# Values of the first four key tiles get two homes, and narrow score tiles of two or four heads share a PSUM bank and one exponential

**Profile.** One profiled execution on the slowest core, in us unless ns is written; L12 is line 12 of the kernel. 1 busy time (PEld: TensorE's weight loads), 2 busy tenths in 40 slices (PEclk: granted clock), 3 DMA queues, 4 the chain that ended last, 5 costly groups with the idle time before them and its releaser, 6 DMA issues.

```text
span 941.0 us, 14055 instructions
## 1 busy us (share of the span) xinstructions
PE 902.3 (96%) x4784; PEld 445.1 (47%) x4784; DVE 691.2 (73%) x1896; ACT 464.5 (49%) x1019; POOL 214.2 (23%) x347
## 2 busy tenths in 40 slices
PE   5999999999999999999999999999999999999996
PEld 3444344335544654446444464435544465334645
DVE  4579989787897878688879786767887775772441
ACT  2345462665555265645563336554662537666221
POOL 3542421100321122121231142111141123111302
PEclk9999999999999999999999999999998999999998
DMA  8981613111210003562120034430220001000000
GB/s 243 320 252 40 211 38 112 35 51 53 63 34 2 1 24 107 172 225 53 51 69 2 0 121 126 137 100 3 63 84 2 1 2 46 2 2 1 12 11 22
DMA packets 72702, 68.07 MB, mean 72 GB/s; under 512 B 9012, under 2 KB 72116, under 8 KB 72628
## 3 DMA queue, kind: packets, MB, share of 16 engines
q1 hardware_dynamic: 72086, 66.65, 23.1%
q10 hardware_dynamic: 544, 0.52, 0.2%
HBM read 37.40 MB, written 29.36 MB: 71 GB/s over the span
## 4 chain that ended last, share of the span: by engine, by line
PE 81%; DVE 11%; ACT 3%; issue 2%; DMA 1%; SPq 1%; POOL 0%; POOLq 0%; DVEq 0%; ACTq 0%
PE psum_X L1352 23%; PE psum_V L1319 13%; PE psum_X L1366 11%; PE psum_X L1300 11%; PE psum_X L1272 11%; DVE row_max L1030 5%; PE psum_X L1332 3%; PE psum_X L1227 2%; PE psum_X L1195 1%; ACT probs L954 1%; DMA wug<-w_up_t 1%; PE psum_X L1243 1%; DVE xr L1137 1%; PE psum_X L1205 1%; DVE psum_X L1036 1%
## 5 line engine op out<-in xcount | busy, mean ns | idle before, releaser
L954 ACT ACTIVATE probs<-psum_X 128x512 f32<-128x512 f32 (+3 forms) x768 | 328.6, 498 | 225.5 <-PE psum_X L1300 215.0
L1352 PE MATMUL psum_X<-late,wug 128*128 128x512 f32 x512 | 256.8, 600 | 1.5 <-ACT late L968 1.1
L1036 DVE CUSTOM_DVE_ANT_0 psum_X<-psum_X,mask 128x128 f32<-128x128 f32 (+3 forms) x384 | 183.7, 504 | 55.2 <-PE psum_X L1272 53.9
L1272 PE MATMUL psum_X<-k_stack,q_stack 96*128 96x512 bf16 (+3 forms) x768 | 217.6, 328 | 5.3 <-DVE row_max L1036 1.4
L1300 PE MATMUL psum_X<-q_stack,k_stack 99*128 99x512 bf16 (+3 forms) x768 | 211.3, 328 | 4.1 <-ACT probs L954 0.8
L874 POOL TENSOR_SCALAR_AFFINE_SELECT probs<-probs 128x512 f32<-128x512 f32 x128 | 82.1, 643 | 416.9 <-ACT probs L954 416.6
L1319 PE MATMUL psum_V<-probs,v_ones 128*32 128x512 f32 (+3 forms) x1536 | 146.7, 500 | 2.3 <-POOL probs L874 1.8
L1033 DVE TENSOR_REDUCE row_max<-psum_X 128x1 f32<-128x512 f32 x192 | 131.2, 683 | 23.7 <-PE psum_X L1272 22.7
L1272 PEld LDWEIGHTS psum_X<-k_stack,q_stack 96*128 96x128 bf16 x768 | 70.9, 98 | 126.7 <-issue 73.5
L1366 PE MATMUL psum_X<-wd,hT 128*128 128x256 f32 x512 | 126.3, 381 | 2.3 <-DVE hT L1161 2.3
L1300 PEld LDWEIGHTS psum_X<-q_stack,k_stack 99*128 99x128 bf16 x768 | 70.8, 97 | 121.7 <-issue 50.3
(11 more groups left out here) (92 smaller groups left out, 648.2 us busy)
## 6 DMA issues: line engine op xcount, KB each, us to landing
k_stack<-k_scratch SPq DMA_DIRECT2D x30, 384.0 KB, 4.3
q_stack<-q_scratch SPq DMA_DIRECT2D x24, 384.0 KB, 5.0
q_scratch<-parts SPq DMA_DIRECT2D x16, 384.0 KB, 2.9
k_scratch<-parts SPq DMA_DIRECT2D x16, 384.0 KB, 3.1
xr<-x SPq DMA_DIRECT2D x8, 512.0 KB, 3.8
q_scratch<-parts SPq DMA_DIRECT2D x16, 256.0 KB, 2.9
k_scratch<-parts SPq DMA_DIRECT2D x16, 256.0 KB, 3.2
out<-xr SPq DMA_DIRECT2D x16, 256.0 KB, 2.1
```

The lines of the kernel that those rows point to most:

```text
L954: nc.scalar.activation(probs[:, slot, h, columns], src[:, columns], ACT.Exp, scale=DH ** -0.5)\
L1036: nc.vector.tensor_tensor_reduce(src[:, 0:keys], src[:, 0:keys], mask[:, CH - keys:CH], 1.0, MASKED, ALU.add, ALU.max, row_max[:, i % 2, c ...
L1272: last = nc.tensor.matmul(dst[:, keys * i:keys * (i + 1)], q_stack[0:KS, a, head + i, P * qt - CH * a:P * (qt + 1) - CH * a], k_stack[0:KS ...
L1352: last = nc.tensor.matmul(psum[bank][:], wug[:, c, j0:j0 + P], x2T[:, c, :], start=(c == 0), stop=(c == DT - 1))
```

**Starting point.**

| | before |
|---|---|
| median of 3 runs | 942.58 us (940.89 to 944.27) |
| profiled execution | 942.72 us |
| its span | 941.0 us |
| PE busy | 902.3 us, 96% of the span |
| DVE busy | 691.2 us, 73% |
| ACT busy | 464.5 us, 49% |
| POOL busy | 214.2 us, 23% |
| mean granted TensorE clock | 0.991 of full speed |

**Reference program.**

```python
def attention(x, W_DQ, W_UQ, W_DKV, W_UK, W_UV, W_O, b_O):        # x is already normalised
    q = (x @ W_DQ.T) @ W_UQ.T
    c_kv = x @ W_DKV.T
    k, v = c_kv @ W_UK.T, c_kv @ W_UV.T                            # 16 heads of 16
    scores = einsum("bhqd,bhkd->bhqk", q, k) / 4
    attn = softmax(where(causal, scores, -inf), axis=-1)
    return einsum("bhqk,bhkd->bhqd", attn, v) @ W_O.T + b_O

def ffn(x, ...):                                                   # x is already normalised
    x = fwht(x * SU_ug) / 64
    x = silu(x @ W_gate.T * scale_gate) * (x @ W_up.T * scale_up)
    return fwht(x * SU_dp) / 64 @ W_down.T * scale_dp

x = x + layernorm(attention(layernorm(x)))
x = x + layernorm(ffn(layernorm(x)))
```

**Patch.**

`v_ones` grows from eight tiles to twelve. In batches 1 and 3 the values of key tiles 0 to 3 are written to tiles 8 to 11, in batches 0 and 2 to tiles 0 to 3; key tiles 4 to 7 keep their one home. So the copy of a batch's first values waits for the products of the batch two before, not of the one before.

For a tile with 256 queries two heads, and for one with 128 queries four heads, are now written side by side into one bank; one exponential reads the bank and writes all of them. The matmuls are as many and as large as before; their bank is handed to ScalarE when the last of them is done. The scheduler's due windows, slacks and the cap on "st" banks change too.

```diff
-    "values": [(-0.031, 0.261), (0.001, 0.051)],
+    "values": [(-0.031, 0.261), (0.031, 0.081)],
...
-    "scores": [(0.013, 0.283), (0.400, 1.000)],
-    "context": [(0.008, 0.411), (0.631, 1.204)],
-    "ffn": [(0.466, 0.960), (1.069, 1.438)],
+    "scores": [(0.004, 0.274), (0.400, 1.000)],
+    "context": [(0.008, 0.411), (0.457, 1.030)],
+    "ffn": [(0.466, 0.939), (1.060, 1.438)],
...
-SLACK = {"PE": 35.0, "ACT": 205.0, "DVE": 51.0, "Pool": 328.0, "SP": 1152.0}
+SLACK = {"PE": 28.0, "ACT": 256.0, "DVE": 51.0, "Pool": 328.0, "SP": 1152.0}
...
-CAPS = {"sa": 2, "st": 4, "gu": 5}
+CAPS = {"sa": 2, "st": 3, "gu": 5}
...
(AT_ENDS: nine of its windows for batches 0 and 3 move, among them context, ffn and values of batch 0, project, scores and values of batch 3)
...
+def heads_shared(a, kt):
+    return CH // (CH * (a + 1) - first_query(a, kt))
+
+def last_scores(a, kt):
+    return kt, QUAD - heads_shared(a, kt)
...
+def home_of_values(b, t):
+    return TT + t if t < TC and b % 2 else t
...
-        put("scores", b, a, [("st", b, a, quad, kt, h) for quad in range(QUADS) for kt in KEY_TILES[a] for h in range(QUAD)])
+        put("scores", b, a, [("st", b, a, quad, kt, h) for quad in range(QUADS) for kt in KEY_TILES[a]
+                              for h in range(0, QUAD, heads_shared(a, kt))])
...
-        v_ones = sb("v_ones", [P, TT, H * VW + 16])
+        v_ones = sb("v_ones", [P, TT + TC, H * VW + 16])
...
                 if kind == "v copy":
-                    if b:
-                        act.wait_ge(products, products_of(b - 1, NCH - 1, QUADS - 1, t + 1))
-                    elif (a, i) == (0, 0):
+                    user, home = b - 1 if a else b - 2, home_of_values(b, t)
+                    if user >= 0:
+                        act.wait_ge(products, products_of(user, NCH - 1, QUADS - 1, t + 1))
+                    elif (b, a, i) == (0, 0, 0):
                         act.wait_ge(pads_ready, 1)
-                    dst = v_ones[:, t:t + 2, 0:H * VW].rearrange("p t (h w) -> p t h w", w=VW)
+                    dst = v_ones[:, home:home + 2, 0:H * VW].rearrange("p t (h w) -> p t h w", w=VW)
...
                 if kind == "exp":
-                    nc.scalar.activation(probs[:, slot, h, columns], src[:, columns], ACT.Exp, scale=DH ** -0.5)\
+                    heads = heads_shared(a, kt)
+                    scores = src[:, 0:heads * (CH - columns.start)].rearrange("p (h n) -> p h n", h=heads)
+                    nc.scalar.activation(probs[:, slot, h:h + heads, columns], scores, ACT.Exp, scale=DH ** -0.5)\
                       .then_inc(psum_taken[bank], 1)
...
                 if kind == "st":
-                    nc.tensor.matmul(dst[:, columns], k_stack[0:KM, head, P * kt:P * (kt + 1)],
-                                     q_stack[0:KM, a, head, columns], start=True, stop=True).then_inc(psum_filled[bank], 1)
+                    width = CH - columns.start
+                    for i in range(heads_shared(a, kt)):
+                        last = nc.tensor.matmul(dst[:, width * i:width * (i + 1)], k_stack[0:KM, head + i, P * kt:P * (kt + 1)],
+                                                q_stack[0:KM, a, head + i, columns], start=True, stop=True)
+                    last.then_inc(psum_filled[bank], 1)
...
                 if kind == "pv":
-                            last = nc.tensor.matmul(psum[bank][32 * h:32 * (h + 1), columns], v_ones[:, kt, col:col + 32],
+                            last = nc.tensor.matmul(psum[bank][32 * h:32 * (h + 1), columns], v_ones[:, home_of_values(b, kt), col:col + 32],
```

More of the change, by code:

```diff
@@ L66 @@
 AT_ENDS = {
-    ("context", 0, 0): (0.063, 0.532), ("ffn", 0, 0): (0.280, 1.167), ("project", 0, 0): (-0.091, -0.071),
+    ("context", 0, 0): (0.265, 0.734), ("ffn", 0, 0): (0.280, 1.167), ("project", 0, 0): (-0.091, -0.071),
     ("scores", 0, 0): (0.177, 0.243), ("values", 0, 0): (0.577, 0.597), ("context", 0, 1): (0.449, 1.039),
[L69 to L74, removed]
+    ("ffn", 0, 1): (1.015, 1.488), ("project", 0, 1): (-0.179, 0.026), ("scores", 0, 1): (0.398, 0.999),
+    ("values", 0, 1): (-0.077, 0.000), ("project", 1, 0): (-0.808, -0.488), ("project", 1, 1): (-0.456, -0.391),
+    ("context", 3, 0): (-0.140, 0.102), ("ffn", 3, 0): (0.388, 1.461), ("project", 3, 0): (-0.695, -0.565),
+    ("scores", 3, 0): (0.070, 0.277), ("values", 3, 0): (0.097, 0.209), ("context", 3, 1): (0.385, 0.921),
+    ("ffn", 3, 1): (0.975, 1.408), ("project", 3, 1): (-0.487, -0.350), ("scores", 3, 1): (0.348, 0.948),
+    ("values", 3, 1): (0.200, 0.410),
 }
@@ L163, in took @@
     if kind == "st":
-        return (CH * (op[2] + 1) - first_query(op[2], op[4])) / 2.4 + 4
+        return heads_shared(op[2], op[4]) * ((CH * (op[2] + 1) - first_query(op[2], op[4])) / 2.4 + 4)
     if kind == "exp":
-        return (CH * (op[2] + 1) - first_query(op[2], op[4])) / 1.2 + 67
+        return heads_shared(op[2], op[4]) * (CH * (op[2] + 1) - first_query(op[2], op[4])) / 1.2 + 67
     if kind == "pv":
@@ L275, in follows @@
         stored = [("store", b, a, 0, dt, part) for dt in {quad // DT for quad in quads} for part in range(3)]
-        return stored + ([("st", b - 1, a, quads[-1], KEY_TILES[a][-1], QUAD - 1)] if b else [])
+        return stored + ([("st", b - 1, a, quads[-1]) + last_scores(a, KEY_TILES[a][-1])] if b else [])
     if kind == "k first":
@@ L280, in follows @@
         stored = [("store", b, a, 1, rest[2] // DT, part) for part in range(3)]
-        return stored + [("st", b - 1, NCH - 1, rest[2], KEY_TILES[NCH - 1][-1], QUAD - 1)]
+        return stored + [("st", b - 1, NCH - 1, rest[2]) + last_scores(NCH - 1, KEY_TILES[NCH - 1][-1])]
     if kind == "v":
@@ L284, in follows @@
     if kind == "v copy":
-        last = [("pv", b - 1, NCH - 1, QUADS - 1, pair_of(NCH - 1, TC * a + 2 * rest[2] + 1))] if b else []
+        user = b - 1 if a else b - 2
+        last = [("pv", user, NCH - 1, QUADS - 1, pair_of(NCH - 1, TC * a + 2 * rest[2] + 1))] if user >= 0 else []
         return [("v",) + rest] + last
@@ L305, in follows @@
     if kind == "mask":
-        return [("exp",) + rest + (QUAD - 1,)]
+        return [("exp",) + rest[:3] + last_scores(a, rest[3])]
     if kind == "pv":
         kts = PAIRS[a][rest[3]]
-        needed = [("mask", b, a, rest[2], kt) if kt >= TC * a else ("exp", b, a, rest[2], kt, QUAD - 1) for kt in kts]
+        needed = [("mask", b, a, rest[2], kt) if kt >= TC * a else ("exp", b, a, rest[2]) + last_scores(a, kt) for kt in kts]
         n = QUADS * a + rest[2] - 2
@@ L396, in chain_after @@
     if kind == "st":
-        last = rest[4] == QUAD - 1 and rest[3] >= TC * rest[1]
+        last = rest[3:] == last_scores(rest[1], rest[3]) and rest[3] >= TC * rest[1]
         return [("exp",) + rest] + ([("mask",) + rest[:4]] if last else [])
@@ L766, in _ @@
                     if b:
-                        wait_filled(sp, "st", b - 1, a, quads[-1], KEY_TILES[a][-1], QUAD - 1)
+                        wait_filled(sp, "st", b - 1, a, quads[-1], *last_scores(a, KEY_TILES[a][-1]))
                     for dt in range(quads[0] // DT, quads[-1] // DT + 1):
@@ L782, in _ @@
                     heads, keys = slice(QUAD * quad, QUAD * (quad + 1)), slice(CH * a, CH * (a + 1))
-                    wait_filled(sp, "st", b - 1, NCH - 1, quad, KEY_TILES[NCH - 1][-1], QUAD - 1)
+                    wait_filled(sp, "st", b - 1, NCH - 1, quad, *last_scores(NCH - 1, KEY_TILES[NCH - 1][-1]))
                     sp.wait_ge(parts_stored[1][quad // DT], 48 * (half(b, a) + 1))
@@ L870, in _ @@
                     b, a, quad, kt = rest_
-                    wait_taken(pool, "st", b, a, quad, kt, QUAD - 1)
+                    wait_taken(pool, "st", b, a, quad, *last_scores(a, kt))
                     slot = probs_turn(op)[0]
@@ L1312, in _ @@
                         else:
-                            wait_taken(pe, "st", b, a, quad, kt, QUAD - 1)
+                            wait_taken(pe, "st", b, a, quad, *last_scores(a, kt))
                     for kt in PAIRS[a][j]:
```

**Estimate beforehand.** The prediction took TensorE to bound the kernel. It summed 3 us for waits and 1 to 2 us for blocked banks and grouped products to 4 us of gain, forecasting 938.5 us, range 929 to 946 us.

**Outcome.** Faster: a run takes 1.1% less time than it did.

The kernel after takes 931.72 us (931.31 to 933.66), the kernel before 942.94 us on the same chip (medians of four runs each). The ratio of the means is 0.9887, with a 95% interval of 0.9864 to 0.9910. It is faster by 11.2 us.

A forecast was written before the change was run, and what follows sets the result against it.

The forecast's parts named there:

- What bounds it: TensorE bounds the kernel, busy 902.3 of 941.0 us; any gain must come from its waits, hidden gaps or a better order.
- ScalarE's saved work is off the path: Little of ScalarE's saved time is on the path: TensorE waited visibly about 2 us for exponentials, 1.8 us for a mask.
- The 27 us of saving: On ScalarE, 768 exponentials become 608, saving 16 us at 128 queries and 11 us at 256, about 27 us.
- Three us for waits: On TensorE, 3 us of gain allowed for waits taken away.
- 1 to 2 us for blocked banks and order: On TensorE, 1 to 2 us for fewer blocked banks and products standing together more often, with fewer tile changes.
- The second home is worth more as freedom for the order than as a wait taken away: Copies of values hardly held TensorE up; the second home lets the next batch's values and context come earlier.
- Products that stand together more often: On TensorE, products grouped more often mean fewer tile changes; part of the 1 to 2 us term.
- the forecast's way to a slower kernel: Shared banks and moved windows split products into more groups; twenty more tile changes give about 948 us; slower: chance 0.20.
- The ends stay: Idle time at the program's two ends, about half of TensorE's 39 us of idle time, stays.

**Why the prediction was right in its direction and wrong in its size.**

**The main cause.** The kernel is faster by 11.2 us (942.9 to 931.7) because the two structures, shared banks and a second home for the values, together make another order of the work possible, in which TensorE loses less time between matmuls; the new constants pick that order. No part does it by itself. Shared banks alone took 965.7 us, shared banks with the second home and the old constants 942.7, the new constants alone 956.7, everything but the second home 962.6, and all together 931.7. That it is the order can be read from the plan that each kernel carries, the scheduler's own model, which reckons with one clock throughout. Its ends fall in the same sequence as the measured times, of which those of before and of both structures with the old constants lie within the noise of each other:

| kernel | end by its plan, us | measured, us |
|---|---|---|
| shared banks alone | 933.4 | 965.7 |
| all but the second home | 931.4 | 962.6 |
| new constants alone | 924.6 | 956.7 |
| before | 913.5 | 942.9 |
| both structures, old constants | 912.9 | 942.7 |
| both structures, old slacks and cap | 912.4 | 938.8 |
| after | 906.1 | 931.7 |

From before to after the plan gains 7.4 us. The rest of the 11.2 us, and why two slacks and a cap gave 7, is not divided further.

**What bounds it: right.** The prediction said that TensorE bounds the kernel and that a gain can come only from waits, from gaps hidden between matmuls or from a better order. TensorE's recorded matmuls stayed at 4784; its visible idle time fell by 2.8 us and its busy time by 8.6 us, which were gaps hidden under the modelled ends of matmuls, at an equal mean clock (0.991 and 0.992). From the start of one matmul to the start of the next, against the closest spacing of the same shape at the full clock, TensorE lost 10.5 us less there (an estimate from the two traces).

**ScalarE's saved work is off the path: right, and the size of the saving was wrong.** With the shared banks kept but every head's exponential issued by itself the kernel took 930.5 us, no slower than with 160 exponentials fewer. The 27 us of saving were forecast by adding durations of single exponentials; the exponentials' busy time fell by 13.8 us (328.6 to 314.8). The durations overlap. In the trace of before, exponentials of 128 queries have a mean duration of 280 ns, and three in a row took 0.62 us:

```profile
L954 ACT ACTIVATE probs<-psum_X 128x128 f32<-128x128 f32 x128 | 28.8, 280 | 31.7 <-PE psum_X L1300 22.2 <-PE psum_V L1319 9.5
```

```profile
685.05 0.62 ACT L954 ACTIVATE probs<-psum_X 128x128 f32<-128x128 f32 x3 [1.10 <-PE psum_X L1300]
```

That is not three times 0.280 us, but an overlap of some 110 ns ((3 x 280 - 620) / 2). The Trainium skill, "ScalarE: Activation LUTs", section "What ACT_TABLE_LOAD costs", gives an overlap of about 93 ns for instructions back to back; the trace shows it somewhat larger.

**Three us for waits, 1 to 2 us for blocked banks and order: the step that failed.** This part of the sum was too small by more than half: 4 us were forecast, 11.2 measured. The 3 us were sized from the waits that the matmul rows show, some 2 us for exponentials and 1.8 us for a mask, and about that much of visible idle time went, 2.8 us. The term that was mis-sized is the 1 to 2 us for freed banks and the order: 8.6 us of gaps under the modelled ends of matmuls went in its place. Waits for banks that can lie in such gaps stand in the rows of the weight loads: for exponentials 43.8 us before and 27.6 us after in the three largest rows, while the matmuls' own fell by less than 3 us. How many of those 16 us TensorE itself lost is not shown. With both structures and the new windows but the old slacks and cap the kernel took 938.8 us, so that even the constants that look smallest, two slacks and one cap, are worth 7 us here, put on last.

**The second home is worth more as freedom for the order than as a wait taken away: right, but it is a condition and not a bonus.** Without it the values of batch 1 were computed at 100 us and could be copied out only at 257 and 268 us, when the products of batch 0 had ended; the two PSUM banks that held them were out of use that long, and the kernel took 962.6 us. With it they were copied at 100.3 us. The kernel before has one home too, but it computes these values only at 236 us; it is the shared banks that let them come early, and the second home that gives them a place to go.

**Products that stand together more often: wrong.** In the order on TensorE each of the 96 pairs of products with the values stands by itself both before and after, and both orders change the tile of TensorE 234 times. So neither this part of the gain nor the forecast's way to a slower kernel, more tile changes, came about. That forecast also priced a change of tile (from the whole array to the 128x32 pieces for the products with the values, or back) too high: it put 5 us on twenty more. In the trace of before, a score product of 512 queries has 0.31 us from its start to the next when a product with the values follows, and 0.22 us when another score product does, so this change costs some 0.09 us and twenty such changes 2 us.

**The ends stay: right.** The first exponential starts at 63.6 us after 63.3; from the last one to the end it is 75.8 us after 77.7.

**What stays open.** The two structures with the old constants already had 7.4 us fewer of the weight loads' waits, and the kernel was no faster (942.7 us). The same measure puts this on the clock: 4.7 us less lost at the full clock than before, 7.1 us more at the lower one, with a mean of 0.984 in that profile. Why it was granted less clock there is open. Nor were the single windows tried one by one.

**What to carry to other kernels.**

A step that fills a shared buffer, and whose reader waits for something far off, makes the buffer captive: before a scheduler may put such a step early, give its result a place to go. Look for the gain of freer buffers in the weight loads' waits as well as the matmuls', as a bound and not as the gain itself (16 us fewer waits went with 11 us here, and 7 fewer with none), and don't count fewer instructions of an engine that isn't the bound. With an order planned ahead, judge a change of structure only together with constants chosen for it: here the same two structures gave 942.7, 938.8 and 931.7 us. And read the end of the plan before and after, which forecast 7.4 of the 11.2 us here.

**What the runs showed that was not expected.**

Two captive banks of six cost some 31 us (962.6 us without the second home against 931.7 with it), and a good part of it through the clock. Between 100 and 250 us, where the banks are captive, TensorE is busy for 133.7 us in place of 146.1, and the mean granted clock is 0.91 in place of 0.98. By the measure from start to start of matmuls, 13 us of the difference were lost at the lower clock. Exponentials in a row overlap by some 110 ns: three of 128 queries took 0.62 us together, with a mean of 0.280 us for one.
